# A two-layer graph attention kernel on one core: 32-bit register tables, and one-hots of layer two made on ScalarE

## The chip, the cores and the metric

The kernel runs on one core of one Trainium2 chip, as one program. The metric is the time of the whole program on the device in microseconds (us). The engines are TensorE (PE, matmul; PEld is its weight load), VectorE (DVE), ScalarE (ACT), GpSimd (POOL) and SyncE (SP); each runs its own instructions in order, and they meet at semaphores.

## The reference, cut to what matters

There are 6250 nodes with 256 features and 200,000 edges, sorted by destination. Two layers of attention over the edges follow each other.

```python
# layer one: 4 heads of 32 on messages m = x @ W_n2m.T
kj    = k[src] + e                                   # e: projected edge features
alpha = einsum('ehc,ehc->eh', q[dst], kj) * scale
alpha = segment_softmax(alpha, dst)
out   = segment_sum((v[src] + e) * alpha, dst)
# layer two: one head of 256 on x, the output of layer one
scores = sum(q[dst] * k[src]) * scale + edge_weight * we + be
attn   = segment_softmax(scores, dst)
out    = segment_sum(v[src] * attn, dst)
```

After each layer come node-wise steps: gates, projections, a feed-forward part, and a layer norm with a residual.

## The kernel before, in words

The edges are cut into tiles of 512 (4 groups of 128, `JT = 4`), the nodes into windows of 128. A tile that touches two windows is worked on once for each: a *pair* is one tile with one window, and there are 440 pairs (`NPAIR`) for 391 tiles (`NS`). Which tile and which window a pair has is worked out on the chip at the start, and written to small tables in memory: `pair_tab` (tile, window and three more numbers for each pair), `slot_tab` (which of 16 buffers holds the tile's gathered rows), `start_tab`. An engine that needs such a number loads it into a register with `load_row`, and addresses with it.

The phases run one after the other: n0 (node projections), edge(L0), n1, edge(L1), n2. In the trace n0 ends at about 160 us, edge(L0) runs to about 2500, edge(L1) from about 2760 to 5200. An edge phase is a loop over 55 chunks of 8 pairs, in which the scores of chunk c and the sums of chunk c-1 (`past`) are made side by side. One engine's part of a chunk is its `emit`. Layer two, per pair:

- POOL gathers the source rows of a tile from HBM (L609), into one of the 16 buffers (`rows`, `x1_rows`).
- DVE makes the one-hot of destinations, `oht` (node by edge, 128x512, `spread_nodes`, L951): a comparison of the destinations with a window's nodes.
- PE makes the queries: 12 matmuls of `oht` with the window's queries `qw` (and 4 small ones for the bias).
- DVE takes the 4 dot products of queries and gathered rows (`dots`, L984).
- In the first part of the next chunk, `mask_scores`, `scan_tiles`, `scan_ends`, `scan_carried` and `subtract` make the segment maximum, with turns on PE (L1413, L1428) in between, and ACT the exponential `prob` (L751).
- Then, in the steps st = 2 to 7, DVE makes the *weighed* one-hots `oh` (edge by node, four of 128x128 per pair, `weigh`, L1105; each is a comparison times `prob`), PE multiplies them with the gathered rows (`back`, 8 matmul instructions `ps<-rows,oh`), and DVE adds the result to the window's sum (`accumulate`, L1125). `SUMMED` says which pairs are summed in which step: one in step 2, one in 3, two in 4, one in 5, two in 6, one in 7 (the back of that last one is issued by PE at the start of the next chunk).

In layer one ACT makes both kinds of one-hots, each by two functions: Abs of a difference, and Relu of one less it (L689 and L693 for `oht`, L699 and L704 for `oh`, which isn't weighed there). DVE has there `add_edges` (L960), `products` (L967), `scores_of` (L972) and `weigh` (L1100).

DVE loads the 8 slots of a chunk at its start, behind a drain (L254), and makes `rel_first` (L942), by which a chunk's start can be found in the trace. `held` turns a slot in a register into an address; ahead of that the register is checked against its bounds, wherever it is used. Each check and each address is an instruction of the engine's queue. SP issues the loads of a pair (`load_pair`), POOL the gathers, ACT the stores of the sums (L715).

Of the kernel before, what the change touches and what calls it, by code (L numbers as in the profile page):

```python
# [16 lines left out]
F32, BF16, I32, U16 = mybir.dt.float32, mybir.dt.bfloat16, mybir.dt.int32, mybir.dt.uint16  # L17
# [31 lines left out]
NO_NODE = 1 << 20  # L49
U = 4  # L50
# [18 lines left out]
def build(nc, a, out):  # L69
    ctx = ExitStack()  # L70
    with ctx:
# [61 lines left out]
        pair_tab = sb("pair_tab", [1, NPAIR, 8], U16)  # L133
        slot_tab = sb("slot_tab", [1, NPAIR], U16)
        start_tab = sb("start_tab", [1, SG * P], U16)
# [50 lines left out]
        prob = [sb(f"prob{b}", [P, NI, HEADS]) for b in range(2)]  # L186
        shrink_in = sb("shrink_in", [HEADS, 1])
# [34 lines left out]
        nq = [sb(f"nq{b}", [P, 3, D + 1], BF16) for b in range(U)]  # L222
# [10 lines left out]
        s_cst = sem("constants_ready")  # L233
        s_win = sem("windows_ready")
# [55 lines left out]
        def edge_sems(n):  # L290
# [3 lines left out]
            s = {x: sem(f"l{n}_{x}") for x in names if n == 0 or x not in ("e", "added", "msgp")}  # L294
# [81 lines left out]
        def _(sp):  # L376
# [36 lines left out]
            def edge_loads(L):  # L413
# [133 lines left out]
        def _(pool):  # L547
# [46 lines left out]
            def gathers(L):  # L594
# [4 lines left out]
                for t in range(NS):  # L599
                    if t % 8 == LEAD - 1:  # L600
                        k = t - LEAD + 1
                        starts.update(zip(range(k, k + 8), load_row(ENGINE.Pool, start_tab[0:1, k:k + 8])))
# [56 lines left out]
        def _(act):  # L659
# [20 lines left out]
            def edge(L):  # L680
# [15 lines left out]
                def edge_nodes(c, par, st):  # L696
# [20 lines left out]
                def emit(c, par, scores, sums):  # L717
                    past, pp = c - 1, 1 - par
                    one_hot = scores and L is L0
# [26 lines left out]
                    if sums:  # L746
# [6 lines left out]
                        act.drain()  # L753
                    for st in range(2, CH):
                        for r in L.summed[st] if sums and L is L0 else ():
                            messages(past, pp, r)
                        if one_hot and more(c, st + 2):
# [68 lines left out]
        def _(v):  # L826
# [17 lines left out]
            v.drain().then_inc(s_win, 1)  # L844
# [51 lines left out]
            v.tensor_scalar(pair_tab[0:1, :, 3], even_i, 64.0, 64.0, ALU.mult, ALU.add)  # L896
# [4 lines left out]
            v.tensor_scalar(pair_tab[0:1, :, 4], row_i, 64.0, 64.0, ALU.mult, ALU.max)  # L901
# [33 lines left out]
            def edge(L):  # L935
# [9 lines left out]
                def spread_nodes(c, st):  # L945

                    c, st = c + st // CH, st % CH
                    g = CH * c + st
                    v.wait_ge(s["ld_row"][st % PLACES], loads_done(L, c, st))
                    after(v, s["q"], g - PLACES + 1)  # L950
                    v.tensor_scalar(oht[st % PLACES][:, :], dst_row[st % PLACES][:, :], node_tab[:, bass.ds(g, 1)], None,  # L951
                                    ALU.is_equal).then_inc(s["oht"], 1)
# [24 lines left out]
                def dots(c, par, st):  # L977

                    g, b = CH * c + st, st % 2
                    v.wait_ge(s["landed"], g + 1)  # L980
# [147 lines left out]
                def emit(c, par, scores, sums):  # L1128
# [506 lines left out]
```

## Time and profile before

| | us |
|---|---|
| median of 3 runs | 5588.47 (5587.51 to 5591.5) |
| the profiled execution, its own time | 5586.28 |
| its span in the profile | 5584.2 |
| DVE busy | 4247.6, 76% of the span |
| PE busy | 3961.4, 71% |
| POOL busy | 3311.8, 59% |
| ACT busy | 1726.7, 31% |

Busy time is counted over the whole span, over phases with different limits, so it has to be read again in a window of each layer.

### The profile page before, as it was taken

Reading aid. Unit: us, or ns where it says so; the run is one execution under the profiler, and the core shown is the slowest. Engines: PE = TensorE matmul, PEld = TensorE weight load, DVE = VectorE, ACT = ScalarE, POOL = GpSimd, SP = SyncE. Lnnn points to the kernel's source line nnn. Section 1 sums busy time; section 2 is a strip of 40 time slices with the busy share of each in tenths; the row PEclk is TensorE's granted clock in tenths of the full one; section 3 lists DMA queues with packets and bytes.
Section 4 is the critical chain, followed back from the end, with each engine's and each line's share of the span. In section 5 each row is a group of like instructions: output and inputs, shape, how many; then the busy total and the mean of one; then the engine's idle time right before and its main releaser. Section 6 shows DMA issues by size and latency. Waiting matters only on the chain.

```text
span 5584.2 us, 113828 instructions
## 1 busy us (share of the span) xinstructions
PE 3961.4 (71%) x26907; PEld 3283.2 (59%) x26907; DVE 4247.6 (76%) x14417; ACT 1726.7 (31%) x4325; POOL 3311.8 (59%) x3637
## 2 busy tenths in 40 slices
PE   7566666666666666666667777777777777777798
PEld 3455655565665565554456565665555566655687
DVE  7677777777777777776577777777777777777688
ACT  1466666666665666663200000000000000000132
POOL 0666666666666666643476666666656666565355
PEclk9888888888888888889988888889888888888999
DMA  6777777777777777754477777777777776777222
GB/s 176 201 197 197 196 201 197 200 197 198 196 197 195 200 196 201 196 140 116 136 205 193 195 188 195 191 193 200 197 189 191 193 195 193 191 198 189 75 80 68
DMA packets 758590, 1012.64 MB, mean 181 GB/s; under 512 B 208448, under 2 KB 515712, under 8 KB 757936
## 3 DMA queue, kind: packets, MB, share of 16 engines
q1 hardware_dynamic: 466880, 497.63, 34.0%
q0 software_dynamic: 150224, 410.39, 28.0%
q10 hardware_dynamic: 140832, 97.33, 5.6%
q8 instruction: 235, 3.85, 0.3%
q14 instruction: 419, 3.43, 0.2%
HBM read 877.38 MB, written 127.50 MB: 180 GB/s over the span
## 4 chain that ended last, share of the span: by engine, by line
DVE 28%; DVEq 17%; issue 17%; PE 12%; DMA 10%; POOL 6%; ACT 5%; ACTq 2%; SPq 1%; POOLq 1%
PE ps L1331 11%; DMA acc_d<-acc 8%; POOL rows L609 5%; DVE oh L1105 4%; DVE rows L960 4%; DVEq L254 4%; DVE acc L1125 3%; ACT oh L699 3%; DVE prod L984 2%; DVEq L1187 2%; DVEq L1185 2%; DVEq L984 2%; DVEq L1169 2%; DVE oht L951 2%; ACTq L759 1%
## 5 line engine op out<-in xcount | busy, mean ns | idle before, releaser
L609 POOL DMA_INDIRECT rows<-kv_d,src_all x1564 | 1527.6, 977 | 914.2 <-issue 458.6
L609 POOL DMA_INDIRECT rows<-x_d,src_all x1564 | 1497.4, 957 | 915.0 <-issue 452.0
L1331 PE MATMUL ps<-qw,oht 128*128 128x128 bf16 (+2 forms) x12320 | 1264.6, 258 | 28.9 <-DVE oht L951 26.0
L1331 PEld LDWEIGHTS ps<-qw,oht 128*128 128x128 bf16 x12320 | 1069.7, 109 | 247.9 <-issue 39.2
L1331 PE MATMUL ps<-rows,oh 128*128 x3520 | 1022.6, 446 | 167.1 <-DVE oh L1105 142.3
L984 DVE SCALAR_TENSOR_TENSOR prod<-rows,ps 128x256 f32<-128x256 f32 x1760 | 638.6, 418 | 379.8 <-PE ps L1331 168.3
L1331 PEld LDWEIGHTS ps<-rows,oh 128*128 128x128 f32 x3520 | 744.7, 220 | 310.5 <-issue 187.3
L960 DVE TENSOR_TENSOR rows<-rows,ps 128x1024 f32 x440 | 537.3, 1221 | 267.4 <-issue 159.6
L729 ACT ACTIVATE pen_r<-ps 128x128 f32<-128x128 f32 (+1 forms) x110 | 29.9, 272 | 2277.6 <-PE ps L1414 2277.6
L1331 PE MATMUL ps<-msg,oh 128*128 128x132 f32 x3520 | 515.4, 294 | 306.5 <-DVE msg L1100 161.0
L1331 PEld LDWEIGHTS ps<-msg,oh 128*128 128x128 f32 x3520 | 447.0, 197 | 356.8 <-DVE msg L1100 342.9
L1331 PE MATMUL ps<-w_c,ea 128*128 128x128 f32 x3520 | 578.5, 318 | 32.7 <-DMA ea<-in_eaT 32.7
L1331 PEld LDWEIGHTS ps<-w_c,ea 128*128 128x128 f32 x3520 | 525.6, 229 | 42.1 <-issue 33.4
L699 ACT ACTIVATE oh<-iota_row,rel 128x128 f32<-128x128 f32 x1760 | 540.0, 386 | 1.3 <-issue 0.7
L1105 DVE TENSOR_SCALAR oh<-iota_row,rel,prob 128x128 f32<-128x128 f32 x1760 | 485.4, 354 | 1.1 <-issue 0.7
L1125 DVE SCALAR_TENSOR_TENSOR acc<-acc,keep_tab,ps 128x132 f32<-128x132 f32 (+1 forms) x770 | 318.6, 414 | 48.9 <-DMA acc_d<-acc 19.4
L1413 PE MATMUL ps<-ident,biased 128*128 128x128 f32 (+1 forms) x110 | 39.9, 363 | 423.6 <-DVEq L1026 423.6
L972 DVE TENSOR_REDUCE score<-prod 128x16 f32<-128x512 f32 x440 | 302.0, 686 | 44.8 <-issue 10.9
L689 ACT ACTIVATE oht<-dst_row,node_tab 128x512 bf16<-128x512 int32 x440 | 306.7, 708 | 87.3 <-DMA dst_row<-in_dst_row 42.3
L693 ACT ACTIVATE oht<-oht,ones 128x512 bf16<-128x512 bf16 x440 | 311.4, 720 | 27.2 <-issue 1.1
L967 DVE TENSOR_TENSOR prod<-rows,ps 128x512 f32<-128x512 f32 x440 | 298.7, 679 | 14.5 <-issue 10.7
L1100 DVE TENSOR_TENSOR msg<-rows,prob 128x512 f32<-128x512 f32 x440 | 292.3, 685 | 1.7 <-issue 1.3
(218 smaller groups left out, 4412.0 us busy)
## 6 DMA issues: line engine op xcount, KB each, us to landing
dst_row<-in_dst_row SPq DMA_DIRECT2D x880, 256.0 KB
qw<-q_d SPq DMA_DIRECT2D x440, 192.8 KB
acc_d<-acc ACTq DMA_DIRECT2D x440, 128.5 KB
ea<-in_eaT SPq DMA_DIRECT2D x440, 128.0 KB
qw<-q_d SPq DMA_DIRECT2D x440, 96.0 KB
acc_d<-acc ACTq DMA_DIRECT2D x440, 66.0 KB
rows<-kv_d,src_all POOLq DMA_INDIRECT x1564
rows<-x_d,src_all POOLq DMA_INDIRECT x1564
```

Of the source, the lines that this page charges most:

```text
L609: pool.indirect_dma_start(out=L.rows[:, t % SLOTS, j, 0:D], out_offset=None, in_=L.table, in_offset=bass.IndirectOffsetOnAxis(ap=src_all[: ...
L689: act.activation(oht[st % PLACES][:, :], dst_row[st % PLACES][:, :], ACT.Abs, scale=-1.0, bias=node_tab[:, bass.ds(g, 1)])
L693: act.activation(oht[st % PLACES][:, :], oht[st % PLACES][:, :], ACT.Relu, scale=-1.0, bias=ones[:, 0:1])\
L699: act.activation(oh[:, st % OHS, j, :], iota_row[:, :], ACT.Abs, scale=-1.0, bias=rel[par][:, st, j:j + 1])
L960: v.tensor_tensor(kv, kv, e_ps(b).rearrange("p (j n) -> p j n", j=JT).unsqueeze(2) .to_broadcast([P, JT, 2, DM]), ALU.add).then_inc(s["add ...
L967: v.tensor_tensor(half, held(kv_rows, slot[CH * c + st])[:, :, 0:DM], q_ps(L, st % 2).rearrange("p (j n) -> p j n", j=JT), ALU.mult)
L972: v.tensor_reduce(score[par][:, st * JT:(st + 1) * JT, :], prod[:, :, st % 2 * DM:(st % 2 + 1) * DM] .rearrange("p j (h n) -> p j h n", h= ...
L984: i = v.scalar_tensor_tensor(out=prod[:, j, :], in0=x1[:, j, 0:D], scalar=1.0, in1=q_ps(L, b)[:, j * D:(j + 1) * D], op0=ALU.mult, op1=ALU ...
L1100: v.tensor_tensor(m, held(kv_rows, slot.pop(g))[:, :, DM:2 * DM].rearrange("p j (h c) -> p j h c", h=HEADS), prob[par][:, st * JT:(st + 1) ...
L1105: i = v.tensor_scalar(oh[:, st % OHS, j, :], iota_row[:, :], rel[par][:, st, j:j + 1], prob[par][:, st * JT + j, 0:1], ALU.is_equal, ALU.mult)
L1125: v.scalar_tensor_tensor(acc[st % ACCS][:, 0:L.AW], old[:, 0:L.AW], keep_tab[:, bass.ds(g, 1)], agg_ps(L, b), ALU.mult, ALU.add).then_inc( ...
L1331: return pe.matmul(out_, lhsT=lhsT, rhs=rhs, start=first, stop=last)
```

## The change

- The tables of register values are 32 bit integers (`I32`) in place of 16 bit (`U16`), and `pair_tab` is split: SP loads 3 values for each pair, and once for every two pairs 4 values of `land_tab`.
- `load_row` takes bounds. A loaded value is checked once, where it is loaded, and no longer at each use. The address in `held` is asked for ahead of the waits.
- In layer two ACT makes `oht` (Abs and Relu, as in layer one), and of the four weighed one-hots of a pair DVE makes two (`BY_DVE = 2`) and ACT two (`weigh_nodes`): Abs of the difference, then in place Relu with scale `prob_neg` and bias `prob`. `prob_neg` is a copy of -prob, made once per chunk. A `back` waits for both engines (`msg` and `msgp`).
- Some node buffers (`nq`) move to other memory, and two start-up semaphores become one.

```diff
-        def load_row(engine, ap):
+        def load_row(engine, ap, low=None, top=None):
-            return nc.values_load_multi_w_load_instructions(ap, engines=[engine])[1]
+            return nc.values_load_multi_w_load_instructions(ap, engines=[engine], min_val=low, max_val=top)[1]
...
-                    t, w, te, even, odd = load_row(ENGINE.SP, pair_tab[0:1, g, 0:5])
-                    landing[g] = even, odd
+                    t, w, te = load_row(ENGINE.SP, pair_tab[0:1, g, 0:3])
+                    if g % 2 == 0:
+                        both = load_row(ENGINE.SP, land_tab[0:1, g:g + 2, :].rearrange("o g n -> o (g n)"), 64, 64 * NS)
+                        landing[g], landing[g + 1] = both[0:2], both[2:4]
...
+                def weigh_nodes(par, st):
+                    for j in range(BY_DVE, JT):
+                        n, o = st * JT + j, oh[:, st % OHS, j, :]
+                        i = act.activation(o, o, ACT.Relu, scale=prob_neg[par][:, n:n + 1], bias=prob[par][:, n, 0:1])
+                    i.then_inc(s["msgp"], 1)
...
-                    one_hot = scores and L is L0
+                    one_hot = scores
...
+                        if L is L1:
+                            act.activation(prob_neg[pp][:, :], prob[pp][:, :, 0], ACT.Copy, scale=-1.0)
...
+                        weighed_here = L.summed[st] if sums and L is L1 else ()
+                        for r in weighed_here:
+                            wait(s["agg"], CH * past + r - OHS + 1)
+                            edge_nodes(past, pp, r, BY_DVE)
+                        spreads = one_hot and more(c, st + 2)
+                        if spreads:
                             spread_nodes(c, st + 2)
+                        if spreads or weighed_here:
                             act.drain()
+                        if spreads:
                             spread_nodes_end((st + 2) % CH)
+                        for r in weighed_here:
+                            weigh_nodes(pp, r)
...
                 def add_edges(c, par, st):
+                    kv = held(kv_rows, slot[CH * c + st]).rearrange("p j (m n) -> p j m n", m=2)
                     v.wait_ge(s["landed"], CH * c + st + 1)
                     v.wait_ge(s["e"], CH * c + st + 1)
-                    kv = held(kv_rows, slot[CH * c + st]).rearrange("p j (m n) -> p j m n", m=2)
...
-                        for j in range(JT):
+                        for j in range(BY_DVE):
                             i = v.tensor_scalar(oh[:, st % OHS, j, :], iota_row[:, :], rel[par][:, st, j:j + 1],
                                                 prob[par][:, st * JT + j, 0:1], ALU.is_equal, ALU.mult)
                         i.then_inc(s["msg"], 1)
...
-                                        load_row(ENGINE.DVE, slot_tab[0:1, CH * c:CH * c + CH])))
+                                        load_row(ENGINE.DVE, slot_tab[0:1, CH * c:CH * c + CH], 0, SLOTS - 1)))
...
-                                if more(c, st + 2):
-                                    spread_nodes(c, st + 2)
...
-                    if L is L0:
-                        pe.wait_ge(s["msgp"], g + 1)
+                    pe.wait_ge(s["msgp"], g + 1)
```

What DVE has at the start of a chunk of layer one, before the change (an ISA row is one or more register instructions, in the queue ahead of the instruction below it; brackets name the semaphores waited for):

```order
L254 TENSOR_LOAD slot_tab
L942 TENSOR_TENSOR rel_first<-dst_row,base_tab 4x1 [waits ld_row0]
L960 ISA [waits l0_e,l0_landed]
L960 ISA x3
L960 TENSOR_TENSOR rows<-rows,ps 128x1024
L1025 TENSOR_TENSOR biased<-score,outside 128x128
L967 ISA [waits l0_q]
L967 TENSOR_TENSOR prod<-rows,ps 128x4x128
```

And after it:

```order
L256 TENSOR_LOAD slot_tab
L256 ISA x16
L964 TENSOR_TENSOR rel_first<-dst_row,base_tab 4x1 [waits ld_row0]
L973 ISA [waits l0_e,l0_landed]
L973 TENSOR_TENSOR rows<-rows,ps 128x1024
L1038 TENSOR_TENSOR biased<-score,outside 128x128
L980 TENSOR_TENSOR prod<-rows,ps 128x4x128 [waits l0_q]
```

Three of the four register instructions ahead of `add_edges` and the one ahead of `products` are gone, here and in each of the chunk's steps; sixteen stand behind the load of the eight slots, ahead of all else in the chunk.

DVE in one step of layer two before (from the last dot product of a step to its sum; the first dot product of a step has three register instructions ahead of it, the others two):

```order
L984 ISA x2
L984 SCALAR_TENSOR_TENSOR prod,score<-rows,ps 128x256
L951 TENSOR_SCALAR oht<-dst_row,node_tab 128x512
L1105 TENSOR_SCALAR oh<-iota_row,rel,prob 128x128 x8
L1011 SCALAR_TENSOR_TENSOR inside<-rel,inside 128x32
L1125 SCALAR_TENSOR_TENSOR acc<-acc,keep_tab,ps 128x257
```

And after:

```order
L997 ISA
L997 SCALAR_TENSOR_TENSOR prod,score<-rows,ps 128x256
L1118 TENSOR_SCALAR oh<-iota_row,rel,prob 128x128 x4
L1024 SCALAR_TENSOR_TENSOR inside<-rel,inside 128x32
L1138 SCALAR_TENSOR_TENSOR acc<-acc,keep_tab,ps 128x257
```

The one-hot `oht` is gone from DVE, half of the weighed ones too (x8 is for two pairs, of which x4 are left), and each dot product has one register instruction ahead of it, the first one too.

ACT in a whole chunk of layer two before (the last row is the stores of five sums, and nothing stands between):

```order
L729 ACTIVATE pen_r<-ps 32x128
L715 DMA acc_d<-acc 128x257 x3
L748 ACTIVATE shrink<-shrink_in 1x1
L751 ACTIVATE prob<-below 128x32
L715 DMA acc_d<-acc 128x257 x5
```

And after, from the exponential to the first `weigh_nodes` of a chunk (L703 and L710 are the Abs and Relu of the weighed one-hots, L693 and L697 those of `oht`):

```order
L762 ACTIVATE prob<-below 128x32
L766 ACTIVATE prob_neg<-prob 128x32
L703 ACTIVATE oh<-iota_row,rel 128x128 x2
L693 ACTIVATE oht<-dst_row,node_tab 128x512
L697 ACTIVATE oht<-oht,ones 128x512
L710 ACTIVATE oh<-oh,prob,prob_neg 128x128 x2
```

The last four rows come again in each of the steps 2 to 7, twice as many one-hots where two pairs are summed, with the stores of sums behind them.

## Rows read from the trace of the kernel before

**Rows 1.** The page: busy time of each engine over the span.

```profile
PE 3961.4 (71%) x26907; PEld 3283.2 (59%) x26907; DVE 4247.6 (76%) x14417; ACT 1726.7 (31%) x4325; POOL 3311.8 (59%) x3637
```

**Rows 2.** Busy time by window (span, PE, PEld, DVE, ACT, POOL, clock, DMA).

```profile
300.00:2300.00 2000.00, 1306.12 (x11028) 1192.12 (x11028) 1579.80 (x3451) 1274.03 (x3036) 1314.85 (x1345) 0.84 0.75 198
2900.00:5100.00 2200.00, 1678.84 (x9977) 1313.89 (x9978) 1658.35 (x7406) 36.32 (x150) 1351.91 (x1413) 0.85 0.73 193
```

**Rows 3.** One line, L942, which stands once per chunk, in both windows.

```profile
L942 DVE TENSOR_TENSOR rel_first<-dst_row,base_tab x47: 146/147/148, 328.3 to 2274.8; 4x1 f32<-4x1 int32 x47
...
L942 DVE TENSOR_TENSOR rel_first<-dst_row,base_tab x50: 146/147/148, 2899.9 to 5070.2; 1x1 f32<-1x1 int32 x50
```

**Rows 4.** Groups by line, layer one (300 to 2300).

```profile
L699 ACT ACTIVATE oh<-iota_row,rel 128x128 f32<-128x128 f32 x1520 | 466.3, 386 | 0.1
...
L693 ACT ACTIVATE oht<-oht,ones 128x512 bf16<-128x512 bf16 x379 | 268.4, 720 | 23.6 <-issue 1.1
L689 ACT ACTIVATE oht<-dst_row,node_tab 128x512 bf16<-128x512 int32 x379 | 263.9, 708 | 40.3 <-DVE acc L1125 24.1 <-DMA acc_d<-acc 8.5 <-PE ps L1331 7.5
```

**Rows 5.** Groups by line, layer two (2900 to 5100).

```profile
L609 POOL DMA_INDIRECT rows<-x_d,src_all x1413 | 1352.6, 957 | 848.4 <-issue 409.4 <-DVE prod L984 378.5 <-PE ps L1331 52.9
L1331 PE MATMUL ps<-rows,oh 128*128 x3171 | 926.1, 448 | 148.8 <-DVE oh L1105 126.6 <-issue 17.3 <-DVE acc L1125 4.0
...
L984 DVE SCALAR_TENSOR_TENSOR prod<-rows,ps 128x256 f32<-128x256 f32 x1591 | 577.3, 418 | 333.2 <-PE ps L1331 155.7 <-issue 119.5 <-SPq L467 56.3
L1105 DVE TENSOR_SCALAR oh<-iota_row,rel,prob 128x128 f32<-128x128 f32 x1584 | 437.2, 354 | 0.0
L951 DVE TENSOR_SCALAR oht<-dst_row,node_tab 128x512 bf16<-128x512 int32 x397 | 197.5, 497 | 0.0
...
L1413 PE MATMUL ps<-ident,biased 128*32 128x128 f32 x50 | 15.1, 301 | 189.5 <-DVEq L1026 189.5
```

**Rows 6.** Timeline of layer one, one step and a chunk's start.

```profile
1208.41 1.22 DVE L960 TENSOR_TENSOR rows<-rows,ps 128x1024 f32 x1 [0.59 <-issue]
...
1210.66 0.35 DVE L1125 SCALAR_TENSOR_TENSOR acc<-acc,keep_tab,ps 128x132 f32<-128x132 f32 x1 [0.16 <-issue]
...
1216.03 0.15 DVE L942 TENSOR_TENSOR rel_first<-dst_row,base_tab 4x1 f32<-4x1 int32 x1 [2.01 <-issue]
```

**Rows 7.** Timeline of one chunk of layer two.

```profile
4005.95 0.15 DVE L942 TENSOR_TENSOR rel_first<-dst_row,base_tab 1x1 f32<-1x1 int32 x1 [2.00 <-issue]
...
4007.74 3.60 PE L1331 MATMUL ps<-rows,oh 128*128 x8
...
4010.62 0.42 DVE L984 SCALAR_TENSOR_TENSOR prod<-rows,ps 128x256 f32<-128x256 f32 x1 [0.58 <-issue]
...
4018.91 0.26 ACT L751 ACTIVATE prob<-below 128x32 f32<-128x32 f32 x1
...
4023.62 2.79 PE L1331 MATMUL ps<-rows,oh 128*128 x8 [2.53 <-DVE oh L1105]
...
4030.38 1.57 PE L1331 MATMUL ps<-qw,oht 128*128 128x256 bf16 x16
...
4032.79 3.74 PE L1331 MATMUL ps<-rows,oh 128*128 x16 [0.84 <-DVE oh L1105]
...
4038.38 2.00 PE L1331 MATMUL ps<-rows,oh 128*128 x8 [0.44 <-issue]
...
4042.39 3.74 PE L1331 MATMUL ps<-rows,oh 128*128 x16 [0.61 <-DVE oh L1105]
...
4047.34 0.48 DVE L1125 SCALAR_TENSOR_TENSOR acc<-acc,keep_tab,ps 128x257 f32<-128x257 f32 x1 [0.17 <-DMA acc_d<-acc]
4049.83 0.15 DVE L942 TENSOR_TENSOR rel_first<-dst_row,base_tab 1x1 f32<-1x1 int32 x1 [2.01 <-issue]
```

**Rows 8.** The chain of waits in that chunk: register instructions of DVE's queue.

```profile
4004.08 1.83 DVEq L254
...
4010.22 0.19 DVEq L984
```

More of the change, by code:

```diff
@@ L15 @@
 from concourse import mybir
-F32, BF16, I32, U16 = mybir.dt.float32, mybir.dt.bfloat16, mybir.dt.int32, mybir.dt.uint16
+F32, BF16, I32 = mybir.dt.float32, mybir.dt.bfloat16, mybir.dt.int32
 ALU = mybir.AluOpType
@@ L49 @@
 NO_NODE = 1 << 20
+BY_DVE = 2
 U = 4
@@ L132, in build @@
         keep_tab = sb("keep_tab", [P, NPAIR])
-        pair_tab = sb("pair_tab", [1, NPAIR, 8], U16)
-        slot_tab = sb("slot_tab", [1, NPAIR], U16)
-        start_tab = sb("start_tab", [1, SG * P], U16)
+        pair_tab = sb("pair_tab", [1, NPAIR, 4], I32)
+        land_tab = sb("land_tab", [1, NPAIR, 2], I32)
+        slot_tab = sb("slot_tab", [1, NPAIR], I32)
+        start_tab = sb("start_tab", [1, SG * P], I32)
         src_all = sb("src_all", [P, NS * JT], I32)
@@ L186, in build @@
         prob = [sb(f"prob{b}", [P, NI, HEADS]) for b in range(2)]
+        prob_neg = [sb(f"prob_neg{b}", [P, NI]) for b in range(2)]
         shrink_in = sb("shrink_in", [HEADS, 1])
@@ L221, in build @@
         norm_x1 = norm_buffers()
-        nq = [sb(f"nq{b}", [P, 3, D + 1], BF16) for b in range(U)]
+        nq = [msg_space[:, b * 512:b * 512 + 512].bitcast(BF16)[:, 0:3 * (D + 1)].rearrange("p (k n) -> p k n", k=3) for b in range(U)]
         used[:] = shared
@@ L232, in build @@
         s_zst = sem("zeros_stored")
-        s_cst = sem("constants_ready")
-        s_win = sem("windows_ready")
+        s_cst = sem("constants_and_windows_ready")
         s_start = sem("starts_ready")
@@ L293, in edge_sems @@
                      "acc", "first", "added")
-            s = {x: sem(f"l{n}_{x}") for x in names if n == 0 or x not in ("e", "added", "msgp")}
+            s = {x: sem(f"l{n}_{x}") for x in names if n == 0 or x not in ("e", "added")}
             for x in ("gathered", "stored"):
@@ L601, in gathers @@
                         k = t - LEAD + 1
-                        starts.update(zip(range(k, k + 8), load_row(ENGINE.Pool, start_tab[0:1, k:k + 8])))
+                        starts.update(zip(range(k, k + 8), load_row(ENGINE.Pool, start_tab[0:1, k:k + 8], 0, NPAIR)))
                     if t >= LEAD:
@@ L694, in spread_nodes_end, with edge_nodes @@
                        .then_inc(s["oht"], 1)
-                def edge_nodes(c, par, st):
-                    for j in range(JT):
+                def edge_nodes(c, par, st, first=0):
+                    for j in range(first, JT):
                         act.activation(oh[:, st % OHS, j, :], iota_row[:, :], ACT.Abs, scale=-1.0,
                                        bias=rel[par][:, st, j:j + 1])
+                def weigh_nodes(par, st):
[3 more added lines that the diff above has]
+                    i.then_inc(s["msgp"], 1)
                 def edge_nodes_end(first, count):
@@ L843, in _ @@
             v.tensor_scalar(d_win[:, :], d_win[:, :], -1.0, None, ALU.add)
-            v.drain().then_inc(s_win, 1)
+            v.drain().then_inc(s_cst, 1)
             v.wait_ge(s_start, 1)
@@ L895, in _ @@
             v.tensor_copy(slot_tab[0:1, :], slot_i)
-            v.tensor_scalar(pair_tab[0:1, :, 3], even_i, 64.0, 64.0, ALU.mult, ALU.add)
+            v.tensor_scalar(land_tab[0:1, :, 0], even_i, 64.0, 64.0, ALU.mult, ALU.add)
             v.tensor_scalar(row_i, row_i, 1.0, None, ALU.add)
@@ L900, in _ @@
             v.drain()
-            v.tensor_scalar(pair_tab[0:1, :, 4], row_i, 64.0, 64.0, ALU.mult, ALU.max)
+            v.tensor_scalar(land_tab[0:1, :, 1], row_i, 64.0, 64.0, ALU.mult, ALU.max)
             v.drain()
@@ L1103, in weigh @@
                     else:
-                        for j in range(JT):
+                        for j in range(BY_DVE):
                             i = v.tensor_scalar(oh[:, st % OHS, j, :], iota_row[:, :], rel[par][:, st, j:j + 1],
@@ L1135, in emit @@
                             add_edges(c, par, 0)
-                        elif not sums:
-                            spread_nodes(c, 0)
-                            spread_nodes(c, 1)
                     if sums:
@@ L1331, in mm @@
                 return pe.matmul(out_, lhsT=lhsT, rhs=rhs, start=first, stop=last)
-            pe.wait_ge(s_cst, 1)
-            pe.wait_ge(s_win, 1)
+            pe.wait_ge(s_cst, 2)
             for gcol in range(SG):
```

12 lines of the change are left out of this document (2 added, 10 removed).

## The prediction

> **What bounds the kernel now.** I read the page first: DVE is busy 76% of the span, PE 71%, ACT only 31% [rows 1]. That is a mean over two layers, so I then read the busy times in a window inside each [rows 2], and divided by the length of a chunk. L942 stands once per chunk: from the first to the last of 47 in layer one it is (2274.8 - 328.3) / 46 = 42.3 us, from the first to the last of 50 in layer two (5070.2 - 2899.9) / 49 = 44.3 us [rows 3].
>
> In layer one DVE works 1579.8 us of 2000, which leaves 420 us idle, or 8.9 per chunk [rows 2]. Of that the load of the eight slots takes 2.0 and the gap ahead of each of eight `add_edges` 0.59, together 6.7, and these gaps end with "issue": DVE waits for no other engine there, but for its own register instructions [rows 6]. So layer one is set by DVE's own queue, and what is taken out of that queue is gained.
>
> In layer two ACT does next to nothing (36 us of 2200), and PE (1678.8) and DVE (1658.4) work about 33.8 and 33.4 us per chunk [rows 2], each with some 10.5 idle. Neither fills the chunk; they wait for each other. PE's waits are to be seen in two groups: 189.5 / 50 = 3.8 us per chunk at its start, until DVE has masked the scores (L1413), and 148.8 us over 49.7 chunks = 3.0 per chunk ahead of the backs, nearly all for DVE's weighed one-hots [rows 5]. One chunk shows where: 2.53 ahead of the first back, then 0.84, 0.44 and 0.61 [rows 7]. At the chunk's end DVE is behind: the last back but one ends at 4042.39 + 3.74 = 4046.13, and the sum that closes DVE's chunk begins at 4047.34, 1.2 later; the load of the next slots comes behind it [rows 7]. So DVE sets the front of the chunk and its end, and PE most of what lies between: a query of 1.57 and a back of 2.0, six and seven or eight times [rows 7].
>
> **The change: register instructions.** A drain alone costs DVE a gap of 0.16, four register instructions one of 0.59 [rows 6], so one costs about 0.11. With one left, the gap ahead of `add_edges` is 0.27, and a chunk of layer one gains 8 x 0.32 = 2.6. The load gets sixteen more. By 0.11 each that is 1.7; but the one register instruction that the chain names takes 0.19 [rows 8], and a check is two, so I take 0.19 + 0.09 = 0.28 for each of eight values, 2.2 us. Sixteen as dear as the loaded values themselves (1.83 / 8 = 0.23 [rows 8]) would be 3.7. Net per chunk of layer one: -0.4, between -0.9 and +1.1; over 54 chunks -22 us, between -49 and +59. On POOL and SP such instructions also move; POOL's gathers take 0.957 us and 28.4 stand in a chunk, 27 us of 44.3 [rows 5], so its queue has room, and what SP loads for a pair is wanted a whole step later. PE's own sixteen lie under its 3.8 us wait at the start.
>
> That the values are 32 bit wide I cost at nothing: no row shows such a load of eight. If it cost twice as much, 1.83 more on 108 chunks, that is +198; if half, -99.
>
> **The change: layer two.** DVE loses eight `oht` of 0.497 us and sixteen weighed one-hots, of which 1584 keep it busy for 437.2 us, 0.276 each [rows 5]: 4.0 + 4.4 = 8.4 us of 33.4 per chunk. Its dot products lose two of three register instructions ahead of the first: the gap of 0.58 [rows 7] becomes about 0.36, or 0.30 if a check is the 0.28 of above; I take -0.28. That is 2.2 per chunk, which pays for the checks at the load. Not all of the 8.4 can reach the end:
>
> - Front, up to the first back. DVE pays 2.2 and gets back three gaps (0.84), three `oht` (1.5) and two one-hots (0.55): -0.7. But the first back now also needs ACT, which begins with `prob`. That comes at +2.2 - 0.56 - 1.0 = +0.6. In the chunk shown `prob` ends at 4019.17 and the back begins at 4023.62, 4.45 later [rows 7]. ACT needs for a copy, two Abs (0.386 each), the two of `oht` (0.708 and 0.720) and two weighed Relu (no row has them; between 0.386 and 0.72, and I take 0.45, as the tiles are those of L699) [rows 4] about 3.6 with its drains: -0.85 + 0.6 = -0.2. I take -0.2, the later of the two.
> - Between: the waits of 0.84, 0.44 and 0.61 for DVE's one-hots are 1.9; I take -1.65, as a back still begins with a weight load.
> - End: DVE with 8 us less is ahead of PE there, and the last sum follows the back at once: -1.2.
>
> That is -3.05 us. ACT adds in a chunk 8 x 1.43 for `oht` and 16 x (0.386 + 0.45) for the rest, 24.8 us of about 41, in order and behind its own stores; one of two steps may come some tenths of a us late. I take off 0.45 for that: -2.6 per chunk, -140 over 54 chunks. **Sum:** 5586.28 - 22 - 140 = 5424 for the profiled execution, which is 2.2 below the median; I say 5424.
>
> ACT's price I weighed once more. L699, with one pointer operand and 128 columns, takes 386 ns [rows 4]. The Trainium skill (ScalarE: Activation LUTs, section "What ACT_TABLE_LOAD costs") gives 186 ns, 0.833 ns per element, and about 93 ns for each pointer operand, which is 386 for this row too, so the trace agrees; for the weighed Relu with two pointers it makes 479, an estimate, and ACT's work 25.3 in place of 24.8, with the sum unchanged.
>
> **Rivals.**
> 1. *PE is the bound, and little is gained.* PE has 33.8 of work, 3.8 at the start and some 2.5 at its turns with DVE, 40 in all, so it leaves 4 us of 44.3. The clock speaks for it too: 0.85 was granted in layer two, and a back with the same instructions takes 3.60 in one place and 2.00 in another [rows 2, 7]; where the lower of its two levels (1.2 of 2.4 GHz) falls on the backs that wait today, the wait removed is not gained. With the front no earlier and 1 us saved in all: -54 - 22, 5510. Chance 0.22 (5470 to 5577).
> 2. *DVE had bound more than I see.* With DVE's 8.4 less, up to PE's 40: -4.3 x 54 - 22 = -254, 5332; with all of it -476, 5110. Against it: after the first back PE waits only 1.9 us in a chunk [rows 7]. Chance 0.13 (below 5360).
> 3. *Slower: ACT comes late at each back.* ACT does Abs, `oht` and the weighing of a pair in one in-order stretch, so the weighing waits for a place of `oht` and a store for a sum, and each of eight backs waits for both engines. The point from which it decides: 8 x more than 3.45 / 8 = 0.43 us. At 0.7 it is +5.6 - 3.05 = +2.55 per chunk, 5702. Against it: a step with one pair takes ACT 2 x 0.386 + 1.43 + 2 x 0.45 = 3.1 and PE 1.57 + 2.0 = 3.6, one with two pairs 4.8 against 5.3; it is ahead, but by 0.5 alone. Chance 0.10. The Trainium skill (ScalarE: Activation LUTs, section "Rules for kernel authors") would leave relu and products to VectorE, and that agrees with the rows so far as the work goes: 0.276 on DVE for one weighed one-hot, 0.84 on ACT.
> 4. *The tables do not do what they say:* a dearer load eats the gain. Twice the load: 5424 + 198 = 5622; checks as dear as loaded values: about 5424 + 162 = 5586. Chance 0.05 for both, most of it within 0.2% or just above.
>
> **How the numbers follow.** The likeliest case, 5360 to 5470, has 0.50; rivals 1 to 4 have 0.22, 0.13, 0.10 and 0.05. A measurement tells 0.2%, 11 us, from no change. Faster: 0.50 + 0.13 + 0.20 of rival 1 = 0.83; same 0.05, which is the end of rival 1 and part of 4; slower 0.12. From 5320 to 5575 the range leaves out about 0.07 below and 0.15 above.
>
> **What will show it.** L942 should stand every 41.7 us in layer two and every 41.9 in layer one; the gap ahead of `add_edges` at 0.25 to 0.30, that ahead of L942 at 4.2; PE's wait ahead of the backs below 1.5 us per chunk, with ACT and no longer DVE as the one that ends it; its wait at the chunk's start longer, near 5; ACT busy in layer two for 50% to 60%. The forecast is wrong if ACT's weighing ends PE's waits at every back, if the start of a chunk grows by more than 3 us, or if layer one moves by more than 60 us either way.

## The result, and the profile after

The changed kernel takes 5151.7 us (median) against 5589.2 before: a ratio of 0.921 (95% interval 0.9196 to 0.9227), 437 us less. One of its runs took 5602.1, at a granted clock of 0.67 and so in a slow state; the ratio is that of the fast runs alone. The forecast was 5424, in a range from 5320 to 5575. So the sign was right, the size was not: the gain is 2.7 times the one that was worked out (437 against 162). The profiled execution took 5147.5, its span is 5145.7.

Read in the same order as before. The page, with the busy time of each engine over the span:

```profile
PE 3775.1 (73%) x26907; PEld 3163.9 (61%) x26907; DVE 3842.3 (75%) x13097; ACT 2938.3 (57%) x7020; POOL 3299.9 (64%) x3637
```

ACT has 1212 us more work, DVE 405 less. But PE has 186 us less too, though it runs the same 26907 matmuls. The windows of both layers say why (columns as in [rows 2]):

```profile
300.00:2200.00 1900.00, 1280.16 (x10874) 1163.27 (x10874) 1559.36 (x3393) 1250.41 (x2977) 1294.03 (x1324) 0.84 0.77 205
2900.00:4700.00 1800.00, 1449.40 (x9604) 1165.08 (x9602) 1243.69 (x5962) 1083.78 (x2482) 1288.37 (x1359) 0.93 0.83 227
```

In layer two the granted clock is 0.93, where it was 0.85 [rows 2]; in layer one nothing moved. ACT is busy for 60% of layer two.

The line that stands once per chunk (L942 before, L964 now), in both windows, each with DVE's idle time ahead of it:

```profile
L964 DVE TENSOR_TENSOR rel_first<-dst_row,base_tab x47: 146/148/192, 322.1 to 2197.9; 4x1 f32<-4x1 int32 x47
...
  issue: 141.3, 47
...
L964 DVE TENSOR_TENSOR rel_first<-dst_row,base_tab x48: 146/147/220, 2919.9 to 4692.1; 1x1 f32<-1x1 int32 x48
...
  issue: 147.5, 48
```

Layer one takes (2197.9 - 322.1) / 46 = 40.8 us per chunk where it took 42.3, layer two (4692.1 - 2919.9) / 47 = 37.7 where it took 44.3 [rows 3]. From the first to the last of the 55 chunks that is 80 us less in layer one and 347 in layer two, of the 438.5 by which the spans differ. The gap ahead of L964 is 3.0 us on the mean in layer one (141.3 / 47) and 3.1 in layer two; it was 2.0 [rows 6, 7], and 4.2 was forecast.

In the chain of waits of layer one, the instructions of DVE's queue at a chunk's start (start us, us, what):

```profile
1015.11 0.60 DVEq L256
1015.75 0.19 DVEq L256
...
1017.69 0.18 DVEq L256
```

The first row is the load of eight slots: 0.60, where it was 1.83 [rows 8]. The eight checks behind it follow each other every 0.28 us, from 1015.75 to 1017.69 and on. So the checks cost what was forecast, and the load got cheaper by 1.2 us. The timeline of layer one shows the same, and the gap ahead of `add_edges` (L973, 0.59 before [rows 6]):

```profile
976.73 0.15 DVE L964 TENSOR_TENSOR rel_first<-dst_row,base_tab 4x1 f32<-4x1 int32 x1 [2.95 <-issue]
...
981.71 1.22 DVE L973 TENSOR_TENSOR rows<-rows,ps 128x1024 f32 x1 [0.30 <-issue]
```

One chunk of layer two, to be laid beside [rows 7]:

```profile
3489.14 0.15 DVE L964 TENSOR_TENSOR rel_first<-dst_row,base_tab 1x1 f32<-1x1 int32 x1 [3.00 <-issue]
...
3490.97 3.32 PE L1339 MATMUL ps<-rows,oh 128*128 x8
...
3497.97 1.48 PE L1339 MATMUL ps<-qw,oht 128*128 128x256 bf16 x12 [0.96 <-ACT oht L697]
...
3500.01 0.24 PE L1435 MATMUL ps<-ident,full 32*128 32x32 f32 x1 [0.56 <-DVEq L1088]
...
3502.94 0.60 DVE L1118 TENSOR_SCALAR oh<-iota_row,rel,prob 128x128 f32<-128x128 f32 x2
3503.09 0.86 ACT L710 ACTIVATE oh<-oh,prob,prob_neg 128x128 f32<-128x128 f32 x2
...
3504.16 2.00 PE L1339 MATMUL ps<-rows,oh 128*128 x8 [1.38 <-DVE oh L1118]
...
3507.42 1.99 PE L1339 MATMUL ps<-rows,oh 128*128 x8
...
3510.68 3.73 PE L1339 MATMUL ps<-rows,oh 128*128 x16
...
3515.67 1.99 PE L1339 MATMUL ps<-rows,oh 128*128 x8
...
3518.92 3.73 PE L1339 MATMUL ps<-rows,oh 128*128 x16
...
3522.68 0.48 DVE L1138 SCALAR_TENSOR_TENSOR acc<-acc,keep_tab,ps 128x257 f32<-128x257 f32 x1 [1.04 <-PE ps L1339]
...
3526.68 0.15 DVE L964 TENSOR_TENSOR rel_first<-dst_row,base_tab 1x1 f32<-1x1 int32 x1 [3.51 <-issue]
```

From the first back (3504.16) to the end of the last but one (3518.92 + 3.73 = 3522.65) there are 18.5 us; before, 22.5 (4023.62 to 4046.13 [rows 7]). No back but the first has a wait in brackets, and the chunk's last sum begins 0.03 us behind the last of these backs, not 1.2. The first back takes 2.00, where it took 2.79 [rows 7]. Query 2 (3497.97) waits for ACT's `oht`, and PE's pause ahead of the turn back (L1435) is only 0.56.

The bracket of the first back names DVE, but DVE's one-hots for it end at 3502.94 + 0.60 = 3503.54, and ACT's at 3503.09 + 0.86 = 3503.95, which is 0.21 ahead of the back. In the trace it is so in each of the 46 chunks over which I took means for the next section: ACT's end later, by 0.37 us on the mean, and the back begins 0.20 to 0.21 behind them. So what ends the wait ahead of the first back is ACT. The chain of waits goes through this stretch in one piece:

```profile
3504.16 18.50 PE ps L1339 x120
3522.68 0.48 DVE acc L1138
```

PE alone is the chain, with 120 instructions: in this part of the chunk the bound has gone from DVE to PE. The groups by line in layer two:

```profile
L1339 PE MATMUL ps<-rows,oh 128*128 x3064 | 812.1, 416 | 55.9 <-DVE oh L1118 53.5 <-issue 2.3
...
L710 ACT ACTIVATE oh<-oh,prob,prob_neg 128x128 f32<-128x128 f32 x766 | 321.6, 478 | 0.0
...
L1118 DVE TENSOR_SCALAR oh<-iota_row,rel,prob 128x128 f32<-128x128 f32 x765 | 228.2, 368 | 0.0
...
L1420 PE MATMUL ps<-ident,biased 128*32 128x128 f32 x48 | 16.4, 342 | 173.0 <-DVEq L1039 173.0
```

PE waits ahead of the backs 55.9 us over 47.7 chunks, 1.2 each, 3.0 before [rows 5]; what is left stands almost wholly ahead of the first back, where the row puts it down to DVE and the ends of the one-hots show ACT. The weighed Relu (L710) takes 478 ns, where 450 was taken. The Trainium skill (ScalarE: Activation LUTs, section "What ACT_TABLE_LOAD costs") makes it 479, an estimate from its price for each pointer operand, and the trace agrees.

### The profile page after: what moved, and what is told of

It reads as the page before. It is cut to its first block, busy times and chain, and to the rows that moved or that the text cites. A ratio compares the mean times of both kernels' runs of the same rounds, so it can differ in the third digit from the quotient of the medians.

```text
span 5145.7 us, 117164 instructions
## 1 busy us (share of the span) xinstructions
PE 3775.1 (73%) x26907; PEld 3163.9 (61%) x26907; DVE 3842.3 (75%) x13097; ACT 2938.3 (57%) x7020; POOL 3299.9 (64%) x3637
## 3 DMA queue, kind: packets, MB, share of 16 engines
q14 instruction: 455, 3.73, 0.3%
## 4 chain that ended last, share of the span: by engine, by line
PE 30%; DVE 26%; DVEq 17%; issue 14%; DMA 5%; POOL 3%; ACT 2%; SPq 1%; ACTq 1%; POOLq 1%
PE ps L1339 28%; DVEq L256 5%; DVE score L985 4%; DVE rows L973 4%; DMA acc_d<-acc 3%; DVEq L1195 3%; DVE acc L1138 3%; DVEq L1193 2%; DVEq L1177 2%; DVE prod L997 2%; POOL rows L613 2%; DVE prod L980 1%; DVE msg L1113 1%; DVE full L1086 1%; DVE fwd L1084 1%
## 5 line engine op out<-in xcount | busy, mean ns | idle before, releaser
L1339 PE MATMUL ps<-qw,oht 128*128 128x128 bf16 (+2 forms) x12320 | 1201.6, 251 | 79.1 <-ACT oht L697 77.6
L1339 PEld LDWEIGHTS ps<-qw,oht 128*128 128x128 bf16 x12320 | 1035.8, 106 | 264.3 <-issue 102.6
L1339 PE MATMUL ps<-rows,oh 128*128 x3520 | 933.3, 417 | 65.0 <-DVE oh L1118 60.5
L693 ACT ACTIVATE oht<-dst_row,node_tab 128x512 bf16<-128x512 int32 x880 | 614.7, 710 | 413.8 <-DMA acc_d<-acc 179.4
L703 ACT ACTIVATE oh<-iota_row,rel 128x128 f32<-128x128 f32 x2640 | 829.5, 386 | 36.4 <-DMA acc_d<-acc 15.2
L1339 PEld LDWEIGHTS ps<-rows,oh 128*128 128x128 f32 x3520 | 695.1, 205 | 169.8 <-issue 69.4
L697 ACT ACTIVATE oht<-oht,ones 128x512 bf16<-128x512 bf16 x880 | 622.9, 720 | 54.1 <-issue 1.7
L973 DVE TENSOR_TENSOR rows<-rows,ps 128x1024 f32 x440 | 537.3, 1221 | 116.5 <-issue 92.9
L1420 PE MATMUL ps<-ident,biased 128*128 128x128 f32 (+1 forms) x110 | 44.3, 402 | 451.1 <-DVEq L1039 451.1
L710 ACT ACTIVATE oh<-oh,prob,prob_neg 128x128 f32<-128x128 f32 x880 | 369.6, 479 | 0.6
L985 DVE TENSOR_REDUCE score<-prod 128x16 f32<-128x512 f32 x440 | 301.9, 686 | 44.2 <-issue 10.2
L980 DVE TENSOR_TENSOR prod<-rows,ps 128x512 f32<-128x512 f32 x440 | 298.8, 679 | 16.6 <-PE ps L1339 9.2
L1420 PEld LDWEIGHTS ps<-ident,biased 128*128 128x128 f32 (+1 forms) x110 | 15.7, 143 | 477.6 <-DVEq L1039 477.6
```

The source lines that it names most:

```text
L693: act.activation(oht[st % PLACES][:, :], dst_row[st % PLACES][:, :], ACT.Abs, scale=-1.0, bias=node_tab[:, bass.ds(g, 1)])
L697: act.activation(oht[st % PLACES][:, :], oht[st % PLACES][:, :], ACT.Relu, scale=-1.0, bias=ones[:, 0:1])\
L710: i = act.activation(o, o, ACT.Relu, scale=prob_neg[par][:, n:n + 1], bias=prob[par][:, n, 0:1])
L973: v.tensor_tensor(kv, kv, e_ps(b).rearrange("p (j n) -> p j n", j=JT).unsqueeze(2) .to_broadcast([P, JT, 2, DM]), ALU.add).then_inc(s["add ...
L980: v.tensor_tensor(half, held(kv_rows, slot[CH * c + st])[:, :, 0:DM], q_ps(L, st % 2).rearrange("p (j n) -> p j n", j=JT), ALU.mult)
L985: v.tensor_reduce(score[par][:, st * JT:(st + 1) * JT, :], prod[:, :, st % 2 * DM:(st % 2 + 1) * DM] .rearrange("p j (h n) -> p j h n", h= ...
```

## Experiments

For layer two of each run I also took from the trace the means over 46 chunks of three stretches: *front*, from the start of the load of the slots to the first back behind `prob`; *between*, from there to the end of the last back but one; *end*, from there to the next load. These are in us:

| kernel | median us | ratio to before (95%) | layer one | layer two | front | between | end |
|---|---|---|---|---|---|---|---|
| before | 5589 | 1 | 42.3 | 44.3 | 19.4 | 22.9 | 1.9 |
| 32 bit alone | 5422 | 0.9705 (0.9685 to 0.9725) | 41.0 | 42.5 | 18.1 | 22.4 | 1.9 |
| all of the register part | 5422 | 0.9697 (0.9679 to 0.9714) | 40.8 | 42.7 | 19.5 | 21.3 | 1.9 |
| one-hots alone | 5230 | 0.9356 (0.9340 to 0.9372) | 42.3 | 37.7 | 17.8 | 19.1 | 0.7 |
| changed, 16 bit | 5352 | 0.9565 (0.9539 to 0.9591) | 42.3 | 40.0 | 19.6 | 19.6 | 0.7 |
| changed | 5152 | 0.9211 (0.9196 to 0.9227) | 40.8 | 37.7 | 18.2 | 18.9 | 0.7 |
| changed, only `oht` on ACT | 5232 | 0.9350 (0.9335 to 0.9366) | 40.7 | 39.4 | 18.4 | 19.7 | 1.4 |
| changed, only the weighing on ACT | 5254 | 0.9390 (0.9370 to 0.9410) | 40.9 | 39.5 | 19.0 | 19.9 | 0.7 |
| before, queries 2 and 3 twice | 5522 | 0.9876 (0.9859 to 0.9892) | 42.3 | 43.0 | 19.6 | 21.5 | 1.9 |
| changed, queries 2 and 3 twice | 5177 | 0.9254 (0.9239 to 0.9270) | 40.8 | 38.3 | 18.9 | 18.5 | 0.8 |
| changed, no checks of slots | 4993 | 0.8929 (0.8914 to 0.8944) | 38.4 | 37.1 | 16.6 | 19.6 | 0.8 |
| the same, three of four on DVE | 4978 | 0.8896 (0.8881 to 0.8911) | 38.4 | 36.9 | 16.7 | 19.3 | 0.8 |

**The width of the tables.** The register part without its checks at the load, and with all one-hots on DVE:

```diff
-        slot_tab = sb("slot_tab", [1, NPAIR], U16)
+        slot_tab = sb("slot_tab", [1, NPAIR], I32)
...
```

(and so for the tables of SP and POOL, which keep the changed kernel's split and bounds).

> 32 bit tables alone, on every engine that loads them; bounds are checked at each use as before on VectorE and TensorE, and VectorE makes all one-hots of layer two. Theory A (a load of eight 32 bit values is itself shorter): the gap ahead of the first instruction of a chunk falls from 2.0 to about 0.75 us, layer one goes from 42.3 to about 41.05 us per chunk, layer two from 44.3 to about 43.1, the whole to about 5450. Theory B (the width costs nothing either way, and what the chunk's start gained came from cheaper checks): 5587, both chunks as before.

It took 5422, and the gap at a chunk's start fell to 33.7 / 43 = 0.78 us:

```profile
L962 DVE TENSOR_TENSOR rel_first<-dst_row,base_tab x43: 146/147/148, 2909.1 to 4690.8; 1x1 f32<-1x1 int32 x43
...
  issue: 33.7, 43
```

Theory A, then. Eight values of 32 bits cost 1.2 us less than eight of 16, in both layers, and with this alone the kernel takes 167 us less. Layer two gained more than the gap (1.8 of 44.3); its granted clock went up as well, from 0.85 to 0.89:

```profile
2900.00:4700.00 1800.00, 1371.26 (x8529) 1079.49 (x8528) 1416.02 (x6321) 30.80 (x127) 1157.48 (x1209) 0.89 0.76 202
```

The whole register part, with checks behind the load and addresses ahead of the waits:

> The whole register part (32 bit tables, checks behind the load, addresses ahead of the waits), with all one-hots of layer two on VectorE. Theory A: the gap at the start of a chunk is about 2.85 (0.6 for the load, 0.28 for each of eight checks), layer one 40.8 per chunk as in the changed kernel, layer two about 44.0, since the checks come ahead of all else there and only two or three gaps are won back; 5490 in all. Theory B: the same in layer one, and in layer two as well, since the load does not differ: the difference to the run with 32 bit tables alone would be all of the gain.

```diff
-                                        load_row(ENGINE.DVE, slot_tab[0:1, CH * c:CH * c + CH])))
+                                        load_row(ENGINE.DVE, slot_tab[0:1, CH * c:CH * c + CH], 0, SLOTS - 1)))
```

5422 again, the same as the width alone. Layer one was as said, layer two better (42.7, 44.0 expected): the front grew by 1.3 through the checks, and between the backs 1.1 was won, and PE's idle time there fell by as much (1.96 to 0.91). That each step's first dot product begins earlier is the likely reason; no run shows it by itself. With all one-hots on DVE, then, moving the checks is worth nothing in sum: what it costs at the chunk's start, it gives back step by step.

And the changed kernel with 16 bit tables:

```diff
-        slot_tab = sb("slot_tab", [1, NPAIR], I32)
+        slot_tab = sb("slot_tab", [1, NPAIR], U16)
...
```

> The changed kernel with its tables 16 bit wide, all else the same. Theory A: eight values take 1.85 us again, 1.25 more for each of 110 chunks: gap at the start 4.1, 42.0 and about 38.9 per chunk, 5285 in all. Theory B: 5150, no difference.

```profile
L964 DVE TENSOR_TENSOR rel_first<-dst_row,base_tab x45: 146/147/221, 2937.5 to 4688.4; 1x1 f32<-1x1 int32 x45
...
  issue: 195.6, 45
```

The gap is 195.6 / 45 = 4.35 us, and layer one takes 42.3, just what it took before the change. The time of 5352 is 67 us above the expectation: layer two lost 2.2 per chunk with a gap 1.3 longer, and its granted clock fell from 0.93 to 0.88.

**The one-hots alone.** The changed kernel with 16 bit tables, checks at each use and addresses behind the waits.

```diff
         def load_row(engine, ap, low=None, top=None):
+            low = top = None
...
```

> The layer two part alone: ScalarE makes oht and two of four weighed one-hots, with 16 bit tables and checks at each use on VectorE and TensorE. If the one-hots are the larger part (theory A): layer one 42.3 as before, layer two about 39.0 (44.3 less the 5.3 that came behind the first back and at the end), 5290 in all. If the prediction's -2.6 for this part was right and the rest came from registers (theory B): layer two 41.7, 5445.

It took 5230, less than either theory said: 6.6 us per chunk of layer two in place of the 2.6 forecast. The front was 1.6 shorter and the end 1.2; "between" lost 3.8. PE's window and its backs, where the clock is 0.92 and a matmul of a back takes 418 ns against 448 [rows 5]:

```profile
2900.00:4700.00 1800.00, 1472.16 (x9621) 1178.86 (x9619) 1246.51 (x5976) 1089.43 (x2495) 1294.48 (x1365) 0.92 0.85 228
```

```profile
L1340 PE MATMUL ps<-rows,oh 128*128 x3064 | 815.9, 418 | 57.2 <-DVE oh L1119 50.4 <-issue 5.9
```

The waits ahead of backs are 1.2 us per chunk (57.2 / 47.7), 1.8 less than before [rows 5]. Taken apart in the trace, over the same 46 chunks: in the stretch "between", PE idled for 1.69 us before and for 0.03 now, which is the -1.65 of the forecast; the rest of the stretch, 21.2 us before and 19.1 now, is PE at work on the same instructions. So 2.2 us of the 3.8 are not waits at all.

Layer two takes 37.7 here, as in the whole change: the one-hots alone reach it. Against this run the changed kernel with 16 bit tables has only the checks moved to the load and the addresses ahead of the waits, and it is 122 us slower (5230 to 5352): layer one is the same, the front of layer two is 1.7 longer, and "between" 0.5 longer and not 1.1 shorter, as PE has no idle time left there (0.03) that could be given back, and the granted clock is 0.88 in place of 0.92. The 32 bit tables then gain those 2.3 us per chunk again (40.0 to 37.7).

**The clock.** The suspicion was PE's granted clock. In layer two it goes between its two levels, 2.4 and 1.2 GHz. Before, the pause ahead of the turn back was 114.7 / 50 = 2.3 us in each chunk, and in 41 of the 46 chunks a long piece at the lower level (10.2 us) began near it and reached into the first backs; in as many the first back took over 3 us. This row is of the kernel before, in the window of [rows 5]:

```profile
L1428 PE MATMUL ps<-ident,full 32*128 32x32 f32 x50 | 13.8, 275 | 114.7 <-DVEq L1075 114.7
```

A test that leaves DVE's work alone: the kernel before, with useless work for PE. The second run of query 2 falls into the pause ahead of the turn back, that of query 3 into the one ahead of the first back (2.53 in [rows 7]).

```diff
-                    for j in range(JT):
-                        for m in range(3):
-                            i = mm(q_ps(L, b)...
+                    for _ in range(2 if L is L1 and st in (2, 3) else 1):
+                        for j in range(JT):
+                            for m in range(3):
+                                i = mm(q_ps(L, b)...
```

> The kernel before, in which TensorE makes queries 2 and 3 of each chunk of layer two twice, 3.0 us more of work per chunk in places where it waits for others. Theory A (the lower clock level follows TensorE's pauses there): the lower level falls from 0.29 of layer two to below 0.2, the first back after them takes 2.0 us and no longer 3.8, and the chunk is 0.5 to 2 us shorter in spite of the added work, 5480 to 5560. Theory B (the pauses don't matter for the clock): 0 to 1.5 us longer per chunk, 5587 to 5670.

With 3 us *more* work per chunk the kernel was 1.24% faster (ratio 0.9876, 0.9859 to 0.9892). The window, the chunks' line (2193.8 us over 51 chunks, 43.0 each), the turn back and some rows of one chunk:

```profile
2900.00:5100.00 2200.00, 1726.29 (x11490) 1382.36 (x11488) 1704.95 (x7610) 37.29 (x154) 1391.27 (x1454) 0.93 0.78 199
```

```profile
L942 DVE TENSOR_TENSOR rel_first<-dst_row,base_tab x52: 147/148/149, 2903.5 to 5097.3; 1x1 f32<-1x1 int32 x52
```

```profile
L1429 PE MATMUL ps<-ident,full 32*128 32x32 f32 x51 | 12.4, 243 | 49.8 <-DVEq L1075 49.8
```

```profile
4023.60 0.30 PE L1414 MATMUL ps<-ident,biased 128*32 128x128 f32 x1 [3.69 <-DVEq L1026]
...
4024.11 3.64 PE L1331 MATMUL ps<-rows,oh 128*128 x8
...
4030.64 2.81 PE L1331 MATMUL ps<-qw,oht 128*128 128x256 bf16 x24
...
4034.39 0.24 PE L1429 MATMUL ps<-ident,full 32*128 32x32 f32 x1 [0.93 <-DVEq L1075]
...
4039.53 2.00 PE L1331 MATMUL ps<-rows,oh 128*128 x8 [1.05 <-DVE oh L1105]
```

The granted clock is 0.93 in place of 0.85, and the lower level has 0.14 of layer two where it had 0.29. PE's pause ahead of the turn back is 49.8 / 51 = 1.0. PE's waits for DVE's one-hots became no shorter (within "between" 2.4 us, where they were 1.7), but PE's own work there went from 21.2 to 19.1 us: as much as with the one-hots on ACT, with none of them moved. The first back takes 2.0 us in each of the 46 chunks. By the trace's record of the clock the lower level had 4.7 us of "between" before and has 0.0 here (0.7 in the changed kernel). The pause that was not filled, at the chunk's start (3.69), still has a slow back behind it (3.64). So Theory A: PE's pauses in the front of the chunk brought the lower level, and the queries and backs behind them paid for it.

The same extra work in the changed kernel:

> The changed kernel in which TensorE makes queries 2 and 3 of each chunk of layer two twice, as in the same experiment on the kernel before. Theory A (the changed kernel has closed those pauses already, and TensorE is the bound behind them): nothing is left to gain from the clock, the lower level stays at about 0.15 of layer two and the chunk grows by 1.5 to 3 us, 5230 to 5310. Theory B (the pauses are still there): as before, 0 to 1.2 us less per chunk, 5085 to 5150.

```profile
2900.00:4700.00 1800.00, 1535.11 (x10625) 1250.52 (x10626) 1232.44 (x5904) 1073.28 (x2459) 1272.75 (x1342) 0.94 0.85 224
```

25 us slower; the clock goes from 0.93 to 0.94, and the lower level from 0.15 of layer two to 0.12. There was little left to gain, as Theory A has it, but its 1.5 to 3 us per chunk were too many: it is half a us, and 5177 lies between the two forecasts. The front is 0.7 longer, "between" 0.4 shorter.

**Which of the two one-hots.** Each half alone: `BY_DVE = 4` with `oht` on ACT, and `spread_nodes` back on DVE with the weighing shared.

> The changed kernel with all four weighed one-hots of a pair on VectorE again; only oht stays on ScalarE. Theory A (TensorE's granted clock is part of the gain, and it is oht on ScalarE that brings it: query 2 comes later and closes TensorE's pause ahead of the turn back): the lower clock level has some 0.17 of layer two as in the changed kernel, against 0.29 before, and layer two takes about 39.5 us per chunk, 5245 in all. Theory B (only the work taken from VectorE counts): half of the 8.4 us per chunk is back, layer two at about 41 and the lower level at 0.25 to 0.29, 5330.

> The changed kernel with oht on VectorE again; two of four weighed one-hots stay on ScalarE. Theory A: query 2 comes early again, the pause ahead of the turn back is there again, the lower clock level has 0.25 to 0.29 of layer two, about 41.5 us per chunk, 5355 in all. Theory B: half of the work is back, as in the other half experiment, about 41, 5330, with no more of the lower level than there.

5232 and 5254; the granted clock is 0.89 and 0.88 in layer two, and the lower level has 0.23 and 0.24 of it. With `oht` on ACT the time is that of Theory A (5245 and 39.5 were expected), but not by its reason: the lower level was to fall to 0.17. With the weighing on ACT the kernel is 76 us faster than the lower of the two forecasts. Nor does the pause ahead of the turn back alone order the clock: it is 0.9 us with `oht` on ACT and 2.1 with the weighing there, with nearly the same share of the lower level; with 32 bit alone it is 2.3, as before, and the lower level has 0.22 in place of 0.29. Against the register part (42.7 per chunk) `oht` gave 3.3, the weighing 3.2 and both together 5.0: either half does most of it, and they share a part of their gain.

**Without checks.** The slots are row numbers modulo 16, so the checks of them, on DVE and on PE, can be left out:

```diff
-            return nc.values_load_multi_w_load_instructions(ap, engines=[engine], min_val=low, max_val=top)[1]
+            return nc.values_load_multi_w_load_instructions(ap, engines=[engine], min_val=low, max_val=top,
+                                                            skip_runtime_bounds_check_because=sure)[1]
```

> The changed kernel without the range checks of the slots on VectorE and TensorE (the slots are row numbers modulo 16, so no value is left unbounded). 16 register instructions less, 2.2 us, at each chunk's start. In layer one VectorE's own queue is the bound and all of it is gained: 38.6 us per chunk. In layer two, if the front of the chunk is set by VectorE, 1.5 to 2.2 less: 35.5 to 36.2; if TensorE or the gathers are the bound there, 0 to 0.5 less. 4935 with the first, 5020 with the second.

```profile
L965 DVE TENSOR_TENSOR rel_first<-dst_row,base_tab x45: 147/148/227, 2936.3 to 4567.5; 1x1 f32<-1x1 int32 x45
...
  issue: 37.6, 45
```

The gap at a chunk's start is 37.6 / 45 = 0.84 us, and the kernel takes 4993, a ratio of 0.8929, between the two forecasts. Layer one gave all of it (40.8 to 38.4). Layer two gave 0.6 of 2.2, near the second theory: the front is 1.6 shorter, but "between" grew by 0.7, of which 0.4 are waits of PE. POOL's gathers there:

```profile
L614 POOL DMA_INDIRECT rows<-x_d,src_all x1381 | 1310.4, 949 | 489.5 <-issue 392.7 <-DMA rows<-x_d,src_all 71.8 <-PE ps L1341 12.7
```

POOL is busy for 1310.4 us of the 1800, and for 392.7 more it waits for nothing that the profile shows, some 0.28 ahead of each gather; together that is 95% of the window, or 35 us of a chunk's 37. So POOL may be near full, if those gaps can't be had shorter, which no run tried; what holds this version in layer two was not tried further, beyond one split:

> The changed kernel without the range checks of slots, and with three of four weighed one-hots on VectorE and one on ScalarE. Theory A (ScalarE's chain of Abs, oht and weighing is now as late as VectorE): 2 us less on ScalarE per chunk against 2 more on VectorE: layer two 36 to 37 per chunk, 4940 to 4990, not slower than with two. Theory B (VectorE still decides when a back begins): 0.5 to 1 us more per chunk, 5020 to 5050.

(`BY_DVE = 3`.) It took 4978, with a ratio to before of 0.8896 (0.8881 to 0.8911) against 0.8929 (0.8914 to 0.8944): a little faster, each against its own runs of the kernel before. Theory A, then: with two on ACT its one-hots for the first back end 0.3 us behind DVE's on the mean, later in 45 of 46 chunks; with one on ACT they end 0.6 ahead of them in all 46.

## Why the prediction was wrong

- **"That the values are 32 bit wide I cost at nothing"** is the first step that failed. It stood as a bound (half the load, -99), but had no term in the sum. The load of eight values costs 1.2 us less: 167 us in the run with the width alone, and 200 between the changed kernel and its 16 bit version (5352 and 5152). No row before showed a load of several 32 bit values; its two bounds (+198 and -99) stood beside the sum and not in its range, and the load fell to a third, beyond the half that the lower one took.
- **"Between: I take -1.65"** is the second, and the larger. The changed kernel gained 4.05 there (22.93 to 18.88). The waits for one-hots went as was said, from 1.69 to 0.05; the other 2.4 came from PE's own pace (21.24 of work to 18.83). The prediction saw the lower clock level in the rows and counted it as a fixed burden on PE, in rival 1 even as a reason against a gain. It follows PE's pauses: filling them with useless work raised the granted clock from 0.85 to 0.93 and took 2.1 off PE's work in this stretch. Which of PE's pauses has to be filled for it is not settled: two were filled at once, and either half of the one-hots moved the clock by some.
- **The 0.45 taken off for a late ACT** was not needed: PE idles for 0.05 us in all between the first back and the last but one. But ACT does end the wait ahead of the first back, as the prediction had it (front: "the later of the two"), though the profile's rows name DVE. The wait ahead of query 2 ends with ACT as well.
- **Front: -0.2** measured +0.1 with 16 bit tables (19.43 to 19.57) and -1.25 with 32 bit ones (18.18), so the gain here is the width's. With the one-hots alone it measured -1.6, where ACT's side of the working without the registers gives -0.2 - 2.2 + 0.56 = -1.84.
- **End: -1.2** measured -1.25: right.
- **Register checks:** 0.28 us per value, 2.2 at the load: right; the gap with 16 bit values and checks was 4.3, and 4.2 was forecast. The net of layer one without the width, -0.4, measured 0.0 (changed kernel at 16 bit).
- **Its own signs:** PE's wait at the chunk's start was to grow to near 5 us and is 173.0 / 48 = 3.6, with the shorter load; with 16 bit tables it is 4.9. Layer one moved by 80 us, over the 60 that the prediction named as a sign of being wrong.
- **Rival 2**, DVE as the bound, came nearest in time (-254 to -476), and for a part of the right reason: "up to PE's 40" took PE's 33.8 us of work as fixed, and it fell to 1449.4 / 47.7 = 30.4.
- **Rivals 1, 3 and 4** did not come. Behind the first back ACT kept ahead of PE, as the rates in rival 3 said.

Of the 275 us that the forecast was short (437 less 162), some 130 are "between" (2.4 us on 54 chunks), 57 the front, 24 the 0.45, and 58 layer one (80 in place of 22). By the parts of the change: layer two's gain is reached by the one-hots alone, 359 us, and layer one's 80 are the register part's, by the width of its tables.

## What to carry to other kernels

An operand's width is a change of its own: where no row shows the new form, carry its cost in the sum with both signs, and measure it alone. Where the granted clock moves within a stage, PE's work is not a fixed floor, and a pause of PE has a price behind it, in the matmuls that follow; a test with useless work in the pause shows it. Where an instruction waits for two engines, look at when the work of each ended before believing the one that a row names. And a range check at a load on the bounding engine is worth a look: here eight of them were 2.2 us per chunk, and leaving out those that can be shown to hold gave another 3%.

## What the runs showed of the hardware

- Eight 16 bit values into registers took 1.83 us [rows 8], eight of 32 bits 0.60. It is not the width alone. On SP four values took 0.85 us at 16 bits and 0.30 at 32, but three took 0.66 and 0.67 (medians; the changed kernel, then the same with 16 bit tables):

```profile
L256 SPq TENSOR_LOAD <-pair_tab x880: 662/670/1241, 154.8 to 4745.6; - x176
L256 SPq TENSOR_LOAD <-land_tab x440: 297/303/785, 155.5 to 4742.8; - x147
```

```profile
L256 SPq TENSOR_LOAD <-pair_tab x880: 652/659/1462, 154.7 to 4950.7; - x176
L256 SPq TENSOR_LOAD <-land_tab x440: 847/854/1590, 155.4 to 4947.6; - x147
```

- The Trainium skill (Runtime: NRT & Kernel Launch, section "Instruction fetch mechanics") gives about 200 ns per register even in bulk, for loads from HBM; these tables lie on chip (`sb`). The 16 bit loads agree (0.23 each for eight), and three 32 bit values (0.22 each), but eight of 32 bits do not (0.08 each), and the measurement decides. The floor of about 600 ns for such a load (DMA: Bandwidth & Descriptors, section "Latency and other measured facts", of the Trainium skill) is undercut by four 32 bit values, 0.30 us.
- A range check of a loaded value is two register instructions, 0.28 us on DVE; leaving out eight took the gap at a chunk's start from 3.1 to 0.84 us.
- Three us of useless matmuls per chunk made the kernel before 1.24% faster, with the granted clock at 0.93 in place of 0.85.
